# Vision tower with selective-scan layers: the patch embedding moved from a stage of its own into the scan layers

**Profiler page.** One profiled execution on the slowest core, in us unless ns is written; L12 is line 12 of the kernel. 1 busy time (PEld: TensorE's weight loads), 2 busy tenths in 40 slices (PEclk: granted clock), 3 DMA queues, 4 the chain that ended last, 5 costly groups with the idle time before them and its releaser, 6 DMA issues. The chain is left out here.

```text
span 4025.4 us, 82509 instructions
## 1 busy us (share of the span) xinstructions
PE 3591.3 (89%) x29335; PEld 1826.9 (45%) x29335; DVE 2922.8 (73%) x4131; ACT 2536.8 (63%) x4741; POOL 2173.0 (54%) x1574
## 2 busy tenths in 40 slices
PE   6995899999999999999999994799999999995998
PEld 4662233333332333333333331466666666664998
DVE  4543899999999999999999993244544444434665
ACT  2432778887787888887878872355555555542554
POOL 0002678888877888888788872023333333323444
PEclk9996999999999999999999995799999999977999
DMA  6531111111111111111111102111111111112332
GB/s 272 235 144 21 10 14 14 14 14 14 14 19 15 15 14 14 14 14 14 14 15 18 15 10 58 34 32 37 44 43 38 38 38 37 33 29 64 94 93 74
DMA packets 480129, 175.39 MB, mean 44 GB/s; under 512 B 403118, under 2 KB 464849, under 8 KB 475504
## 3 DMA queue, kind: packets, MB, share of 16 engines
q1 hardware_dynamic: 458976, 127.30, 15.0%
q0 software_dynamic: 14128, 38.06, 2.6%
q10 hardware_dynamic: 6624, 4.75, 0.4%
HBM read 120.32 MB, written 52.16 MB: 43 GB/s over the span
## 5 line engine op out<-in xcount | busy, mean ns | idle before, releaser
L504 POOL TENSOR_TENSOR hc<-h_ring,c_st 128x870 f32<-128x870 f32 x688 | 1286.3, 1877 | 395.6 <-DVE h_ring L496 323.3
L496 DVE TENSOR_TENSOR_SCAN h_ring<-a,dx_ps 128x870 f32<-128x870 f32 x688 | 1352.8, 1966 | 23.5
L481 ACT ACTIVATE a<-dt_ps,a_neg 128x432 f32<-128x432 f32 x1376 | 778.8, 618 | 159.4 <-PE dt_ps L440 150.2
L440 PE MATMUL dt_ps<-dt,spread 32*128 32x435 f32 x2752 | 831.8, 583 | 0.6 <-POOL dt L564 0.4
L440 PE MATMUL dx_ps<-dtx,spread 32*128 32x435 f32 x2752 | 694.0, 581 | 116.7 <-DVE h_ring L496 116.1
L489 DVE TENSOR_TENSOR dx_ps<-dx_ps,b_st 128x870 f32<-128x870 f32 x688 | 720.6, 1047 | 90.3 <-PE dx_ps L440 88.9
L1272 DVE TENSOR_REDUCE mx<-s_ps 128x4 f32<-128x580 f32 x320 | 243.8, 763 | 514.6 <-PE s_ps L1241 513.4
L440 PEld LDWEIGHTS dx_ps<-dtx,spread 32*128 32x128 f32 x2752 | 208.3, 185 | 587.5 <-DVE h_ring L496 383.1
L1347 POOL TENSOR_TENSOR oT<-o_sb,rec 128x290 f32<-128x290 f32 x128 | 99.8, 802 | 469.0 <-ACT rec L1339 469.0
L471 PE MATMUL y_ps<-hc,gather 128*32 128x435 f32 x2752 | 330.7, 553 | 16.3 <-POOL hc L504 16.3
L440 PEld LDWEIGHTS dt_ps<-dt,spread 32*128 32x128 f32 x2752 | 290.9, 185 | 101.5 <-ACT a L481 97.3
(11 more groups left out here) (289 smaller groups left out, 5925.1 us busy)
## 6 DMA issues: line engine op xcount, KB each, us to landing
slab<-in_x_dram SPq DMA_DIRECT2D x11, 4992.0 KB, 18.1
rows_c<-rows SPq DMA_DIRECT2D x152, 129.0 KB
h<-outb SPq DMA_DIRECT2D x43, 217.5 KB, 2.2
hT<-h SPq DMA_DIRECT2D x32, 290.0 KB, 3.1
h<-proj SPq DMA_DIRECT2D x129, 71.5 KB, 3.9
h_again<-proj SPq DMA_DIRECT2D x129, 71.5 KB, 3.9
proj<-res POOLq DMA_DIRECT2D x11, 832.0 KB, 12.2
hW<-h SPq DMA_DIRECT2D x32, 256.0 KB, 3.4
```

What stands on the lines that cost most here:

```text
L440: return pe.matmul(out, spread[32 * r:32 * (r + 1), q, :, :].rearrange("d e n -> d (e n)"), src[32 * r:32 * (r + 1), :], start=True, stop= ...
L481: nc.scalar.activation(a[r][:, k, :, 1:L], dt_ps[:, k, 0:T].rearrange("d (g l) -> d g l", g=G)[:, :, 1:L], ACT.Exp, scale=a_neg[:, l, 4 * ...
L496: nc.vector.tensor_tensor_scan(h[r][:, :, :].rearrange("p k t -> p (k t)"), a[r][:, :, :, :].rearrange("p k g l -> p (k g l)"), u, 0.0, AL ...
L504: nc.gpsimd.tensor_tensor(hc[r][:, :, :], h[r][:, :, :], c_st[l][:, :].rearrange("p (o t) -> p o t", o=1).broadcast_to([P, 2, T]), ALU.mul ...
```

**Old kernel.**

| | us |
|---|---|
| median of 3 runs | 4023.2 (4018.01 to 4031.05) |
| the profiled execution's own time | 4027.07 |
| its span in the profile | 4025.4 |
| PE / DVE / ACT / POOL busy in the span | 3591.3 / 2922.8 / 2536.8 / 2173.0 |
| PE / DVE / ACT / POOL busy from 0 to 330 us | 284.2 / 144.8 / 113.1 / 13.1 |
| PE / DVE / ACT / POOL busy from 1000 to 1500 us (scan layers) | 457.0 / 490.7 / 399.7 / 400.4 |
| granted clock there | 0.99 |

**Task.**

```python
patches = x.reshape(B, C, PW, P1, PH, P2)
patches = patches.transpose(0, 2, 4, 3, 5, 1).reshape(B, PW * PH, P1 * P2 * C)
out = concatenate([cls, einsum('bnp,dp->bnd', patches, W) + b], axis=1) + pos_emb
h = concatenate([cls_tok, out], axis=1)
...
for i in range(2):                                # the scan layers, on _layernorm(h)
    A = -exp(A_log[i]); Bm = h_in @ W_B[i] + b_B[i]; Cm = h_in @ W_C[i] + b_C[i]
    dt = softplus(h_in @ W_dt[i] + b_dt[i])
    a = exp(dt[..., None] * A); u = (dt * h_in)[..., None] * Bm[:, :, None, :]
    h_state = scan(h = a * h + u, over the tokens)
    y = einsum('bln,bldn->bld', Cm, h_state) + D_skip[i] * h_in
    y = gelu(y) @ W_mix[i] + b_mix[i]
    h_in = h_in + (y - mean(y)) / sqrt(var(y) + eps) * ln_g[i] + ln_b[i]
h = h + (h_in @ W_dec + b_dec)
h = h + attention_and_experts(_layernorm(h))
```

**Modification.**

`embed_patches` and `proj` are gone. The scan layers' own loads bring the pixels of three images: 16 rows of pixels of a patch by 3 colours make 48 partitions, and the same pixels shifted by 8 columns make 48 more, in 18 DMAs a group. The embedding of a group is then eight products of 96 rows (98 in the first, whose two more rows bring position and bias), 429 columns each, read at a stride of 16 elements. Four stand in each run, two at slot 3 and two at slot 4, in `y_ps`; ScalarE copies each half out, GpSimd adds the halves into one of four `h0` buffers, which serve the decoder too. For that `y_ps` has to be free in the middle of a run: the sums of y move from slots 0, 2, 4 and 6 to slots 1, 6 (two) and 7, with eight `hc` buffers in place of four.

```diff
-def embed_patches(nc, x, W, b_tok, pos, identity_ready, ident, proj_dram, stored):
...
-LAG_H, LAG_Y = 1, 4
+LAG_H = 1
+ROWS = CH * PSZ
+HALF_E = PSZ // 2
+PATCHES = G * NPATCH
...
-        h0 = sb("h0", [D, G, L])
-        h0_again = sb("h0_again", [D, G, L])
+        xg = [sb(f"xg{i}", [2 * ROWS + 2, G, PW, PH * PSZ]) for i in range(2)]
+        w_rows = sb("w_rows", [D, CH * PSZ * PSZ])
+        w_order = sb("w_order", [D, HALF_E, 2 * ROWS])
+        w_tok = sb("w_tok", [2 * ROWS + 2, HALF_E, D])
+        h0_half = [sb(f"h0_half{i}", [D, PATCHES]) for i in range(2)]
+        h0 = [sb(f"h0_{i}", [D, G, L]) for i in range(4)]
...
-        hc = [sb(f"hc{i}", [P, 2, T]) for i in range(RING)]
+        hc = [sb(f"hc{i}", [P, 2, T]) for i in range(PAIRS)]
...
+        first_of = lambda g: min(G * g, B - G)
+
+        def load_images(sp, g):
+
+            i = g % 2
+            for half in range(2):
+                e0 = HALF_E * half
+                for c in range(CH):
+                    r0 = ROWS * half + PSZ * c
+                    for k in range(G):
+                        sp.dma_start(xg[i][r0:r0 + PSZ, k, :, 0:PH * PSZ - e0],
+                                     x[first_of(g) + k, c, :, e0:].rearrange("(w q) j -> q w j", q=PSZ)).then_inc(x_in[i], 16)
...
 @block.sync (set-up)
+                load_images(sp, 0)
                 for dst, src in loads:
                     sp.dma_start(dst, src).then_inc(loaded, 16)
+                sp.wait_ge(ones_made, 3)
+                sp.dma_start(w_tok[2 * ROWS + 1:2 * ROWS + 2, 0, :],
+                             prm["b_tok"].rearrange("(o d) -> o d", o=1)).then_inc(ones_in, 16)
+                for i in range(2):
+                    for k in range(G):
+                        sp.dma_start(
+                            xg[i][2 * ROWS:2 * ROWS + 1, k, :, :].rearrange("p w (j e) -> p (w j) e", e=PSZ)[:, :, 0:1],
+                            prm["pos"][0:1, 1:, :], allow_slow_non_contiguous=True).then_inc(ones_in, 16)
+                load_images(sp, 1)
...
 @block.tensor (set-up)
+                for e in range(HALF_E):
+                    pe.wait_ge(w_ordered, e + 1)
+                    ins = pe.transpose(dx_ps[0][0:2 * ROWS, e * D:(e + 1) * D], w_order[:, e, :], ident[:, :])
+                ins.then_inc(w_turned, 1)
...
 @block.vector (set-up)
+                dve.wait_ge(w_in, 16)
+                for e in range(HALF_E):
+                    nc.vector.tensor_copy(w_order[:, e, :].rearrange("d (s c q) -> d s c q", s=2, c=CH),
+                                          w_rows[:, :].rearrange("d (q s e c) -> d e s c q", s=2, e=HALF_E,
+                                                                 c=CH)[:, e]).then_inc(w_ordered, 1)
+                dve.wait_ge(w_turned, 1)
+                for i in range(2):
+                    nc.vector.tensor_copy(
+                        w_tok[0:2 * ROWS, 4 * i:4 * i + 4, :].rearrange("p e d -> p (e d)"),
+                        dx_ps[0][0:2 * ROWS, 512 * i:512 * i + 512]).then_inc(w_made, 1)
...
-        patches_of = lambda t, k: t[:, k, 2:L].rearrange("d (w h) -> d w h", w=PW)
+        patches_of = lambda t: t[:, :, 2:L]
+        parts_done = lambda g: g + 1 if g < 2 else 2 * g
...
+        def embed(pe, g, half, es):
+
+            pe.wait_ge(x_in[g % 2], every_image * (g // 2 + 1))
+            first, last = (0, HALF_E) if half is None else (HALF_E // 2 * half, HALF_E // 2 * (half + 1))
+            for e in es:
+                k = 2 * ROWS + 2 if e == 0 else 2 * ROWS
+                ins = pe.matmul(y_ps[:, 0:PATCHES], w_tok[0:k, e, :],
+                                xg[g % 2][0:k, :, :, :].rearrange("p g w (j e) -> p (g w j) e", e=PSZ)[:, :, e],
+                                start=(e == first), stop=(e == last - 1))
+            if es[-1] == last - 1:
+                ins.then_inc(embedded, 1)
+
+        def part_of(g, half):
+
+            return g if half is None else 2 * g - 2 + half
+
+        def take_embedded(act, g, half):
+
+            m = part_of(g, half)
+            act.wait_ge(embedded, m + 1)
+            if half is None:
+                nc.scalar.activation(patches_of(h0[g]), y_ps[:, 0:PATCHES].rearrange("d (g p) -> d g p", g=G),
+                                     ACT.Copy).then_inc(emb_read, 1)
+            else:
+                at_least(act, h0_made, g - 2)
+                nc.scalar.activation(h0_half[half][:, :], y_ps[:, 0:PATCHES], ACT.Copy).then_inc(emb_read, 1)
+
+        def add_halves(pool, g):
+
+            pool.wait_ge(emb_read, parts_done(g))
+            at_least(pool, dec_mm, g - 3)
+            halves = [t[:, :].rearrange("d (g p) -> d g p", g=G) for t in h0_half]
+            nc.gpsimd.tensor_tensor(patches_of(h0[g % 4]), halves[0], halves[1], ALU.add).then_inc(h0_made, 1)
+
+        def begin_y(pe, l, s, parts):
 
             at_least(pe, gelu_made, s)
+            pe.wait_ge(emb_read, parts)
...
-                    ins = pe.matmul(y_ps[32 * r:32 * (r + 1), 0:T], gather[:, q, :], hc[i % RING][:, k, :], start=False,
+                    ins = pe.matmul(y_ps[32 * r:32 * (r + 1), 0:T], gather[:, q, :], hc[i][:, k, :], start=False,
...
-            at_least(pool, summed, c - RING + 1)
-            nc.gpsimd.tensor_tensor(hc[r][:, :, :], h[r][:, :, :],
+            at_least(pool, summed, c - PAIRS + 1)
+            nc.gpsimd.tensor_tensor(hc[j][:, :, :], h[r][:, :, :],
...
-            pe.wait_ge(h0_in, 16 * G * (g + 1))
+            if g < 2:
+                pe.wait_ge(emb_read, parts_done(g))
+            else:
+                pe.wait_ge(h0_made, g - 1)
             at_least(pe, mm_free, taken)
-            pe.matmul(mm, center[:, :], flat(h0), start=True, stop=True).then_inc(h0c_mm, 1)
+            pe.matmul(mm, center[:, :], flat(h0[g % 4]), start=True, stop=True).then_inc(h0c_mm, 1)
...
-            run(None, None, (0, 0, 0), 0)
-            run((0, 0, 0), None, None, MM_PRE[0])
-            run(None, (0, 0, 0), (0, 1, 1), MM_PRE[0])
-            run((0, 1, 1), None, (1, 2, 0), 2 * MM_PRE[0] + MM_POST[0])
-            run((1, 2, 0), (0, 1, 1), (0, 3, 2), 2 * MM_PRE[0] + MM_POST[0] + MM_PRE[1])
+            run(None, None, (0, 0, 0), 0, (0, None))
+            run((0, 0, 0), None, None, MM_PRE[0], (1, None))
+            run(None, (0, 0, 0), (0, 1, 1), MM_PRE[0], (2, 0))
+            run((0, 1, 1), None, (1, 2, 0), 2 * MM_PRE[0] + MM_POST[0], (2, 1))
+            run((1, 2, 0), (0, 1, 1), (0, 3, 2), 2 * MM_PRE[0] + MM_POST[0] + MM_PRE[1], (3, 0))
 
             def round_of(i, taken, ahead):
-                run((0, 2 * i - 1, i), (1, 2 * i - 2, i - 2), (1, 2 * i, i - 1), taken)
+                run((0, 2 * i - 1, i), (1, 2 * i - 2, i - 2), (1, 2 * i, i - 1), taken,
+                    (i + 1, 1) if i + 1 < n else None)
                 run((1, 2 * i, i - 1), (0, 2 * i - 1, i), (0, 2 * i + 1, i + 1) if ahead else None,
-                    taken + MM_POST[1] + MM_PRE[1])
+                    taken + MM_POST[1] + MM_PRE[1], (i + 2, 0) if i + 2 < n else None)
...
 @block.sync (scan)
-            start = lambda g: min(G * g, B - G) if isinstance(g, int) else G * g
-
-            def patches_from(g, k):
-                return proj_dram[:, :, bass.ds(start(g) + k, 1), :].rearrange("d w o h -> d w (o h)")
-
-            def load(g):
-                at_least(sp, h0c_mm, g)
-                for k in range(G):
-                    sp.dma_start(patches_of(h0, k), patches_from(g, k)).then_inc(h0_in, 16)
-
-            def again(g):
-                at_least(sp, dec_mm, g)
-                for k in range(G):
-                    sp.dma_start(patches_of(h0_again, k), patches_from(g, k)).then_inc(again_in, 16)
+            def images(g):
+
+                sp.wait_ge(embedded, parts_done(g - 2))
+                load_images(sp, g)
 
             def store(g):
                 sp.wait_ge(out_made, g + 1)
-                sp.dma_start(h1_dram[:, bass.ds(start(g), G), :], outb[:, :, :]).then_inc(out_stored, 16)
-
-            load(0)
-            again(0)
-            for g in range(1, 4):
-                load(g)
+                sp.dma_start(h1_dram[:, first_of(g):first_of(g) + G, :], outb[:, :, :]).then_inc(out_stored, 16)
+
+            images(2)
+            images(3)
             for g in range(ngroup):
+                if g + 4 < ngroup:
+                    images(g + 4)
...
 @block.tensor (scan), run(...)
-                if pairs is None and post is not None:
-                    for j in range(PAIRS - LAG_Y, PAIRS, 2):
-                        sum_two(pe, post[1], j)
+                if emb == (0, None):
+                    pe.wait_ge(w_made, 2)
+                    pe.wait_ge(ones_in, 16 * (1 + 2 * G))
+                    embed(pe, 0, None, range(HALF_E))
                 for j in range(PAIRS):
                     if pairs is not None:
                         spread_dx(pe, pairs[0], pairs[1], j)
@@ -749,13 +641,13 @@
```

(142 more changed lines are left out.)

**Predicted.** VectorE was taken as the limit in the scan layers, with slack on TensorE, ScalarE and GpSimd. From 4023 us, 270 gained at the embedding stage, 8 lost to filling and 42 to waits gave 3803 us, range 3755 to 3895.

**After the run.** The kernel now needs 2.1% more time.

The kernel takes 4112.6 us (median of 4 runs, 4084.8 to 4130.4) against 4027.1 us before (4 runs, 4018.0 to 4033.6): ratio 1.0208, 95% interval 1.0141 to 1.0274. It became about 2% slower. The profiled execution took 4123.07 us, its span is 4121.4 us, 96.0 us more than before.

The account below looks back on a forecast made before the run.

Parts of the forecast that it names:

- A full-width product takes 0.73 us from start to start: Scan layers, TensorE: two embedding products add 1.46 us to a slot, so slots 3 and 4 hold 3.3 us each.
- the strongest way to a slower kernel: Slots 3 and 4: reading at stride 16 triples 0.73 us a product, 4.5 us lost a run, about 4180 us; slower 0.04.
- The buffer of one pair: Scan layers, between TensorE and VectorE: one pair of about 3.0 us absorbs slots 3 and 4 at 3.3 us each.
- The crowd behind the moved sums: Slots 6 and 7, sums of y meeting three decoding products: VectorE waits 0.5 us more in 84 runs, 42 us lost.
- The removed stage: Embedding stage ahead of the scan layers: first centering product near 75 us in place of 345.69 us, 270 us gained.
- The filling of the pipeline: Start of the scan layers: group 1's eight products stall the filling pipeline, 8 us lost.
- The two later stages stay: The two stages after the scan layers: their time was to stay unchanged.

**Why the prediction was wrong.**

The prediction was 3803 us, faster with a chance of 0.95; the kernel takes 4113 us and is 2% slower.

- The main cause is the strided read of the moving operand. Each embedding product reads 429 pixels that lie 16 elements apart, and TensorE takes 1.44 us for it, where products of the same width on contiguous data take 0.73. With contiguous pixels (so not those of the reference) and nothing else changed but the left out position and bias rows, the kernel took 3912.6 us, 200 us less than with the change and 2.7% less than before it. A run of eight pairs got 2.3 us shorter (28.23 less 25.94 us), 197 us in 86 runs. Without the stride the change would have been a gain.
- The step that failed: "A full-width product takes 0.73 us from start to start [...] Two embedding products add 1.46 us to a slot, so slots 3 and 4 hold 3.3 us each, which a buffer of one pair absorbs". The two products add 3.0 us, and a slot holds about 4.8, against the 3.0 us that VectorE takes for a pair. VectorE waits 1.3 to 1.8 us on average in each of two slots of every run, 3.3 us together. The prediction named a strided read as the strongest way to a slower kernel, but priced it at three times 0.73 us (4180 us) and gave slower 0.04 in all. Twice was enough. No product of this width in the kernel before read its moving operand at a stride, so the size could not be read from its trace, and that was reason for a greater chance.
- The buffer of one pair also absorbs less than was said, and this failed with it. The prediction took 4.5 us of loss from two slots of 6.2 us against VectorE's 6.0 us for two pairs, so it let the buffer cover 1.9 us; by that allowance twice 0.73 us would have cost only 1.7 us a run, and the kernel, at about 3950 us, would still have been faster. Measured were 3.3 us lost of the 3.6 us by which the two slots are too long. At slot 3 TensorE first waits for GELU, 0.85 us in most runs, and starts its products with part of the buffer gone. With contiguous products 0.38 us and 0.86 us of waiting are left in a group at the high clock, and 1.1 us a run on average, in which the stretches at the low clock have a part: VectorE waited about 2 us more behind the 12 of 64 pairs of products that took over 2.3 us instead of 1.6.
- The crowd behind the moved sums was seen, and was too small: "VectorE to wait 0.5 us more in each of 84 runs", 42 us, for the sums of y that now stand together with other products at slots 6 and 7. The waits at slots 7 and 0 are 2.2 us in every second run, 1.1 us a run. With the sums put one to a slot the kernel took 4040.9 us with 0.92 us a run less, 79 us in all, and equalled the kernel before (ratio 1.0025, 0.9997 to 1.0053).
- The removed stage was right: 270 us were expected, 283 us came. The 36 image loads and the small ones did delay the start, but the first centering product came at 62.6 us and not at 75. The filling of the pipeline was right too: from the centering to the third run it took 99.3 us against 93.8 before, 5.5 us more where 8 were put down.
- "The two later stages stay" is open by 28 us: they took 1563 us, and 1535 before. Their code is the same. The attention alone (from its first to its last score product) took 1032 us before, 1048 after, and 1018 to 1045 in the six other kernels that share its code. All that follows the scan layers took 1539 to 1569 us in those six, so 1563 us lies within their spread, and part at least of the 28 us is the spread between executions; no run here tells what the rest is.

The sum of what was found: 283 us gained; 197 us lost to the stride and 79 to the crowd of sums, each measured on its own; some 75 us more in the scan layers (351 less both), which no run took apart. This sum is not a true division, for the two measured gains do not add: with both edits the kernel took 3928.7 us, as with contiguous pixels alone, and a run still 2.1 us more than before the change (25.97 against 23.91), 177 us in 86 runs. VectorE's waits at slots 4 and 5, behind the four contiguous products, hold nearly all of it, 2.0 us a run. There the trace shows TensorE's granted clock at 0.95 in place of 0.98, and 29 of 62 pairs of products at slot 3 slow, with about 2 us of wait behind each, where with contiguous pixels alone it was 12 of 64. What makes the clock fall there more often is open.

**What to carry to other kernels.**

Before a product is moved to an operand that another layout left strided, measure one such product: one f32 pixel from each 16 bytes doubled it here. Work put on an engine that is not the bottleneck was free here only in slots that stayed near the bottleneck's own step (3.0 us a pair): the buffer of one pair covered little, for two slots of 3.3 us with a wait for GELU in the first still cost 0.4 to 0.9 us a run at the high clock. So sum the slots and not the run, and count what the slot already waits for. Look at the granted clock of both runs before a difference is put down to the work taken out: with the products cut to 16 columns it fell from 0.97 to 0.81.

**What the runs showed of the hardware.**

- A pass of TensorE over 429 f32 columns takes 0.365 us when they lie side by side, 0.41 when they lie 2 elements apart, 0.76 when 4 and 0.72 when 16 apart, at the high clock. In the Trainium skill the page "SBUF — State Buffer" (section "Door 1: The DMA port swizzle", the note on cachelines) says that SBUF has lines of 16 bytes and that full bandwidth needs at least two accesses to a line. By that rule 2 elements are near free and 4 are not, and the traces agree (0.41 and 0.76 us). The same place says that 4 f32 elements can be strided over for free; the kernel with pixels 4 apart differs, 0.76 us a pass, and the measurement decides.
- The strided pass does not get slower when the clock does. In the kernel with pixels 4 elements apart two products took 3.22 us at a granted clock of 1.00, and four took 6.45 us at 0.50. Windows and timeline of that kernel:

```profile
1216.00:1226.00 10.00, 9.46 (x28) 2.82 (x28) 7.31 (x5) 7.75 (x13) 6.44 (x5) 1.00 1.18 115
88.00:100.00 12.00, 12.00 (x28) 4.15 (x25) 7.76 (x6) 2.27 (x4) 5.26 (x3) 0.50 0.01 2
```

```profile
89.36 6.45 PE L329 MATMUL y_ps<-xg,w_tok 96*128 96x429 f32 x8
...
1217.37 3.22 PE L329 MATMUL y_ps<-xg,w_tok 96*128 96x429 f32 x4
```

  Contiguous products did follow the clock. In the kernel with pixels side by side two took 1.60 us at 1.00 and 3.07 us at 0.50:

```profile
1816.82 3.07 PE L329 MATMUL y_ps<-xg,w_tok 96*128 96x429 f32 x4
...
1816.50:1820.00 3.50, 3.50 (x9) 1.20 (x11) 2.45 (x2) 2.76 (x5) 2.41 (x2) 0.50 1.21 109
```

  A strided read thus costs next to nothing at 1.2 GHz (1.61 us a product against 1.54) and half the speed at 2.4, so a kernel measured at the low clock would hardly show it.
- Four products a run cut to 16 columns each brought the mean granted clock from 0.97 to 0.81 and left the time at 4036.9 us, only 76 us under the change, though the products they replace hold TensorE for 472 us (328 products of 1.44 us; the first two groups' 16 were left whole). One run.
